# The order of each engine's work: from ranks weighed at build time to a written list

**Profiler page.** The page is one execution under the profiler, slowest core; times in us unless marked ns, Lnnn a source line. Parts: engine busy times, 40 slices in busy tenths (PEclk is TensorE's granted clock), DMA queues, the critical chain, the costliest instruction groups (busy, mean ns, idle before and its releaser), DMA issues.

```text
span 254.1 us, 6129 instructions; the slowest of 8 cores (251.8 to 254.1 us)
## 1 busy us (share of the span) xinstructions
PE 226.4 (89%) x2164; PEld 212.1 (83%) x2164; DVE 179.2 (71%) x674; ACT 187.6 (74%) x475; POOL 152.1 (60%) x187
## 2 busy tenths in 40 slices
PE   6698679966999999999999999999999989899770
PEld 6697569955899989998999999899889978798660
DVE  3258999888843552731384549999999989969674
ACT  2897996989989649879386867954976998965420
POOL 2798773788478976693257420443166965569522
PEclk9799759999799999999999999999999999999997
DMA  6994050272000140010000000000000000001002
GB/s 162 265 256 147 5 120 4 74 166 77 3 21 3 44 123 3 0 44 0 1 3 0 4 0 3 0 4 0 3 0 3 6 0 3 0 3 43 22 22 83
DMA packets 10654, 10.90 MB, mean 43 GB/s; under 512 B 768, under 2 KB 10496, under 8 KB 10496
## 3 DMA queue, kind: packets, MB, share of 16 engines
q1 hardware_dynamic: 10624, 10.50, 15.1%
HBM read 9.45 MB, written 1.05 MB: 41 GB/s over the span
## 4 chain that ended last, share of the span: by engine, by line
PE 35%; ACT 28%; DVE 15%; POOL 14%; issue 3%; DMA 3%; POOLq 0%; DVEq 0%; ACTq 0%
PE bank L751 19%; ACT e L1001 5%; PE bank L889 5%; DVE bank L1067 4%; ACT xn L973 3%; ACT p L1006 3%; PE bank L815 3%; POOL hT L734 2%; POOL rstd L690 2%; ACT xT L961 2%; ACT xn L982 2%; DVE p L1063 2%; PE bank L925 2%; DMA stage<-in_L_gnn_WcT 2%; POOL xT L724 2%
## 5 line engine op out<-in xcount | busy, mean ns | idle before, releaser
L1067 DVE CUSTOM_DVE_ANT_0 bank<-bank,bias 128x128 f32<-128x128 f32 x152 | 38.8, 326 | 14.5 <-PE bank L908 11.5
L1001 ACT ACTIVATE e<-bank,neg_max 128x128 f32<-128x128 f32 x128 | 35.7, 433 | 3.5 <-DVE neg_max L1067 3.5
L751 PE MATMUL bank<-xT,w_w 128*128 128x256 f32 x240 | 32.7, 286 | 1.3 <-DVE xT L1063 0.8
L724 POOL TENSOR_TENSOR xT<-xn,xT 128x512 fp32r<-128x512 f32 x20 | 25.7, 1290 | 9.9 <-ACT xT L961 9.9
L751 PEld LDWEIGHTS bank<-xT,w_w 128*128 128x128 f32 x240 | 29.7, 189 | 1.8 <-ACT p L1006 0.9
L751 PE MATMUL bank<-w_o,xT 128*128 128x256 f32 x192 | 28.8, 299 | 1.9 <-ACT xn L973 1.7
L689 POOL TENSOR_SCALAR var_eps<-mean_var 128x2 f32<-128x2 f32 x24 | 6.8, 283 | 39.1 <-DVE mean_var L1107 38.4
L751 PEld LDWEIGHTS bank<-w_o,xT 128*128 128x128 f32 x192 | 25.4, 197 | 2.7 <-issue 1.9
L718 POOL TENSOR_TENSOR x<-x,rows_all 128x512 f32<-128x512 f32 x16 | 20.6, 1288 | 9.2 <-PE bank L815 8.0
L889 PE MATMUL bank<-w_w,hT 128*128 128x256 f32 x192 | 25.7, 283 | 0.0
L751 PE MATMUL bank<-xT,w_q 128*128 128x256 f32 x144 | 25.1, 299 | 0.6 <-ACT xT L961 0.3
(11 more groups left out here) (95 smaller groups left out, 583.8 us busy)
## 6 DMA issues: line engine op xcount, KB each, us to landing
stage<-in_L_gnn_w SPq DMA_DIRECT2D x8, 256.0 KB, 3.6
rows_all<-in_rows SPq DMA_DIRECT2D x1, 1536.0 KB, 11.4
x<-in_x SPq DMA_DIRECT2D x4, 256.0 KB, 5.0
out<-x SPq DMA_DIRECT2D x4, 256.0 KB, 2.2
adj<-in_adj SPq DMA_DIRECT2D x4, 128.0 KB, 7.3
stage<-in_L_gnn_WcT SPq DMA_DIRECT2D x2, 256.0 KB, 3.5
stage<-in_L_gnn_Wo SPq DMA_DIRECT2D x2, 256.0 KB, 3.6
stage<-in_L_gnn_wq SPq DMA_DIRECT2D x1, 256.0 KB, 5.2
```

What stands on the lines that cost most here:

```text
L724: nc.gpsimd.tensor_tensor(xT[s][:, 1], full(s), xT[s][:, 0].bitcast(F32), ALU.subtract).then_inc(rest_ready.sem, 1)
L751: last = mm(dst, *pair, start=n == m == c == 0, stop=n == len(PAIRS) - 1 and c == C - 1, skip_group_check=True)
L1001: last = activation(e[:, item(s, l, i) % E_RING, g, :], by_block(u)[:, g], ACT.Exp, scale=-1.0, bias=neg_max[turn(s, l)][:, b, n:n + 1])
L1067: return V.tensor_tensor_reduce(out=scores, in0=scores, in1=mask, op0=ALU.add, op1=ALU.min, scale=-scale, scalar=GREATEST, accum_out=neg)
```

**Old kernel.**

- device time, slowest core, three runs: 257.87, 255.48, 257.55 us; median 257.55
- span of the profiled execution: 254.1 us (cores 251.8 to 254.1)
- TensorE busy: 226.4 us (89%)
- VectorE, ScalarE, GpSimd busy: 179.2, 187.6, 152.1 us
- TensorE idle from 76.2 to 228.7 us: 3.7 us
- filler matmuls (L790) on TensorE: 60, of them 34 in the first 25.4 us, 11.9 us in all
- granted TensorE clock, dies: 0.963 and 0.958

**Task.**

```python
def reference(x, adj, ...):
    x = L0(x, adj)   # layernorm, 8-head attention with bias 0.1*adj, + residual, layernorm, gelu MLP of width 1024, + residual
    x = L1(x, adj)   # twice: one head of width 128, softmax over edges, context @ Wc, layernorm(x + ctx)
    x = L2(x, adj)   # 8-head attention, output product, layernorm(x + h)
    x = L3(x, adj)   # one head of width 256, layernorm(x + out @ Wo + bo)
    return x
# masked scores are -inf (or -1e10) before the softmax; everything is float32
```

**Patch.** The rank, its tables and the choice among ready operations are gone. In their place stands a table `ORDER` with one list per engine, and `ordered()` runs a forward count: at each step the head of the engine whose next operation can start soonest is taken. Durations in `STEPS` are altered; the operations, their dependencies and the instructions of each are the same. Banks and fillers are derived as before, from the new start times.

```diff
-    "DVE": {"bias": (1325, 1405), "edges": (1430, 1500), "stats": (1066, 1090), "T_lo": (600, 130), "k_lo": (786, 450),
-            ... "mask": (953, 1090), ... "centre": (724, 800), "w_lo": (600, 682)},
-    "POOL": {"consts": (850, 980), "rstd": (1250, 1210), ... "affine": (2580, 2640), ... "h_lo": (1230, 390), ... "T_rest": (1230, 390)},
+    "DVE": {"bias": (1500, 1580), "edges": (1430, 1500), "stats": (960, 990), "T_lo": (600, 160), "k_lo": (786, 460),
+            ... "mask": (990, 1125), ... "centre": (790, 870), "w_lo": (600, 682)},
+    "POOL": {"consts": (850, 980), "rstd": (1650, 1620), ... "affine": (2620, 2700), ... "h_lo": (1240, 500), ... "T_rest": (1240, 640)},
-MOVED_FIRST = {("load", 0): 1050, ...}
+MOVED_FIRST = {("load", 0): 1700, ...}
-PATIENCE = 20
-SWITCH = 3000
-EARLIER = {...}
-EARLIER_IN = {...}
-EARLIER_AT = {...}
+ORDER = {
+    "SP":
+        "load.0.0 load.1.0 w_load.2.0 load_cols.0.0 load_adj.0.0 load.3.0 w_load.0.0 w_load.3.0 load_adj.2.0 w_load.1.0 load_adj.1.0 load.2.0 "
...
+    "PE":
+        "T.0.0 T.1.0 v.0.0 T.3.0 k.0.0 q.0.0 q.1.0 S.0.0 k.1.0 S.0.0.1 S.0.0.2 S.0.0.3 T.2.0 v.1.0 S.1.0 S.1.0.1 P.0.0 S.1.0.2 S.1.0.3 "
+        "P.0.0.1 q.2.0 O.0.0 P.0.0.2 P.0.0.3 O.0.0.1 k.2.0 O.0.0.2 O.0.0.3 v.2.0 S.2.0 S.2.0.1 S.2.0.2 P.1.0 T.0.0a S.2.0.3 P.1.0.1 P.1.0.2 "
...
+    "DVE":
+        "stats.0.0 stats.1.0 bias.0.0 stats.3.0 v_rest.0.0 stats.2.0 k_lo.0.0 bias.2.0 q_lo.0.0 bias.1.0 mask.0.0 mask.0.0.1 q_lo.1.0 "
+        "k_lo.1.0 mask.0.0.2 mask.0.0.3 v_rest.1.0 P_lo.0.0 mask.1.0.1 mask.1.0.2 P_lo.0.0.1 O_out.0.0 mask.1.0 P_lo.0.0.2 P_lo.0.0.3 "
+        "O_out.0.0.1 O_out.0.0.2 O_out.0.0.3 k_lo.2.0 mask.1.0.3 q_lo.2.0 P_lo.1.0 v_rest.2.0 mask.2.0 mask.2.0.2 o_add.0.0 stats.0.mid "
+        "P_lo.1.0.1 mask.2.0.1 P_lo.1.0.2 P_lo.1.0.3 O_out.1.0.1 O_out.1.0.2 O_out.1.0 mask.2.0.3 O_out.1.0.3 P_lo.2.0 P_lo.2.0.2 k_lo.3.0 "
+        "P_lo.2.0.1 O_out.2.0.1 O_out.2.0 bias.3.0 q_lo.3.0 P_lo.2.0.3 mask.3.0 mask.3.0.1 mask.3.0.2 o_add.1.0 stats.1.mid O_out.2.0.2 "
...
+    "POOL":
...
+        "add_row.3.3 norm.1.3 rstd.0.3 add_row.1.3 T_rest.1.3a affine.0.3 rstd.1.3 v_low.3.3 norm.2.3 affine.1.3 T_rest.2.3a norm.3.3 "
+        "add_row.0.4 rstd.2.3 T_rest.3.3a affine.2.3 rstd.3.3 add_row.1.4 affine.3.3 rstd.0.4 add_row.3.4 add_row.2.4 rstd.1.4 rstd.2.4 "
+        "rstd.3.4",
+}
-def earlier(op):
...
-    rank = {op: way[op] + earlier(op) for op in ops}
...
-        op = max((o for o in can if engine[o] == engine[lead] and soonest[o] <= limit),
-                 key=lambda o: (rank[o] - SWITCH * switch(o), -place[o]))
-        can.remove(op)
+    named = {token(op): op for op in after}
+    turns = {engine: [named[word] for word in words.split()] for engine, words in ORDER.items()}
...
+    while len(start) < len(after):
+        heads = [turns[e][at[e]] for e in HOP if at[e] < len(turns[e])]
+        op = min((o for o in heads if not missing[o]), key=soonest)
+        t = soonest(op)
+        if t >= never:
+            raise ValueError("no bank comes free")
+        at[engine[op]] += 1
```

More of the change, by code:

```diff
@@ L93 @@
             "P1_out": (270, 380), "u_out": (490, 600), "w_hi": (520, 630)},
-    "DVE": {"bias": (1325, 1405), "edges": (1430, 1500), "stats": (1066, 1090), "T_lo": (600, 130), "k_lo": (786, 450),
[L95 to L98, removed]
+    "DVE": {"bias": (1500, 1580), "edges": (1430, 1500), "stats": (960, 990), "T_lo": (600, 160), "k_lo": (786, 460),
+            "q_lo": (786, 150), "v_rest": (602, 680), "mask": (990, 1125), "P_lo": (598, 677), "O_out": (534, 612), "o_add": (790, 870),
+            "y_add": (609, 692), "mask1": (457, 595), "p_inv": (90, 150), "rescale": (792, 870), "centre": (790, 870), "w_lo": (600, 682)},
+    "POOL": {"consts": (850, 980), "rstd": (1650, 1620), "gate": (300, 270), "affine": (2620, 2700), "add_row": (1230, 1290),
+             "v_low": (1110, 1140), "norm": (1010, 1055), "h_lo": (1240, 500), "w_lo_pool": (1240, 1300), "T_rest": (1240, 640)},
 }
@@ L101 @@
 STEP = {name: step for steps in STEPS.values() for name, step in steps.items()}
-STEP_IN = {("T_full", "0"): (722, 825), ("T_full", "0m"): (722, 825), ("T_full", "0a"): (722, 825), ("T_full", "3a"): (722, 825),
+STEP_IN = {("T_full", "0"): (905, 1000), ("T_full", "0m"): (905, 1000), ("T_full", "0a"): (722, 825), ("T_full", "3a"): (722, 825),
            ("T_hi", "0"): (524, 630), ("T_hi", "0m"): (524, 630), ("T_hi", "0a"): (524, 630), ("T_hi", "3a"): (524, 630), ("T_hi", 3): (524, 630),
-           ("qk_out", 4): (490, 600), ("rstd", 1): (940, 890), ("rstd", 2): (940, 890), ("rstd", 4): (940, 890),
+           ("qk_out", 4): (490, 600), ("rstd", 1): (1010, 980), ("rstd", 2): (1010, 980), ("rstd", 4): (1010, 980),
            ("o_add", 0): (600, 680), ("o_add", 3): (600, 680), ("S1", 4): (888, 1053)}
 MOVED = {"load": 1500, "load_adj": 420, "load_cols": 250, "load_rows": 6000, "w_load": 780}
-MOVED_FIRST = {("load", 0): 1050, ("w_load", JOB["k0"]): 1600, ("w_load", JOB["q0"]): 1600}
+MOVED_FIRST = {("load", 0): 1700, ("w_load", JOB["k0"]): 1600, ("w_load", JOB["q0"]): 1600}
 HOP = {"SP": 100, "PE": 50, "ACT": 40, "DVE": 40, "POOL": 85}
@@ L132 @@
-EARLIER_IN = {(0, '0'): 479846, (0, '0a'): 112216, (0, '0m'): 578207, (0, '3a'): -912873, (0, 'mid'): 113519, (0, 0): 476889, (0, 1): 497727, (0, 2):
[6 rows of a table removed]
-EARLIER_AT = {('A', 1): -21216, ('A', 2): 49723, ('A', 4): -173224, ('O', 0): -15239, ('O', 3): -8183, ('O_out', 0): 716742, ('P', 0): -107870, ('P', 3):
[3 rows of a table removed]
[L143 to L165, removed]
-    595532, ('w_load', 10): -97399, ('w_load', 11): -100776, ('w_load', 13): 442, ('w_load', 14): -68639, ('w_load', 15): -11152, ('w_load',
-    16): -14057, ('w_load', 17): -23605, ('w_load', 3): -987, ('w_load', 4): -132809, ('w_load', 5): 63665, ('w_load', 6): -100551, ('w_load',
-    7): -15961, ('w_load', 8): -25982, ('w_load', 9): -79679, ('w_mm', 16): -141498, ('w_mm', 17): -232251, ('y', 0): 49971}
@@ L171 @@
+ORDER = {
[20 rows of a table added]
+    "ACT":
[21 rows of a table added]
+    "DVE":
[20 rows of a table added]
+    "POOL":
[12 rows of a table added]
+}
 TAKER = {"T": "T_lo", "k": "k_lo", "q": "q_lo", "v": "v_rest", "S": "exp", "P": "P_lo", "O": "O_out", "o": "o_add", "h": "gelu",
@@ L315, in step, with token @@
     return (*STEP_IN.get((name, l), STEP[name]), moved)
-def earlier(op):
-    name, s, l, _ = op
-    if in_stream(op):
-        return EARLIER.get(name, 0) + EARLIER_IN.get((s, l), 0) + EARLIER_AT.get((name, l), 0)
-    return EARLIER.get(name, 0) + EARLIER_IN.get(s, 0) + EARLIER_AT.get((name, s), 0)
+def token(op):
+    name, s, l, i = op
+    return f"{name}.{s}.{l}.{i}" if i else f"{name}.{s}.{l}"
 def ordered():
     after = graph()
-    ops = list(after)
-    place = {op: n for n, op in enumerate(ops)}
-    engine = {op: ENGINE[op[0]] for op in ops}
-    took = {op: step(op) for op in ops}
-    before = {op: [] for op in ops}
+    named = {token(op): op for op in after}
+    turns = {engine: [named[word] for word in words.split()] for engine, words in ORDER.items()}
+    assert all(ENGINE[op[0]] == engine for engine, ops in turns.items() for op in ops)
+    assert sorted(token(op) for ops in turns.values() for op in ops) == sorted(named)
+    engine = {op: ENGINE[op[0]] for op in after}
+    took = {op: step(op) for op in after}
+    before = {op: [] for op in after}
     for op, deps in after.items():
@@ L336, in ordered @@
             before[d].append(op)
-    way, todo = {}, {op: len(before[op]) for op in ops}
-    ends = [op for op in ops if not before[op]]
-    while ends:
-        op = ends.pop()
-        occupied, until, moved = took[op]
-        way[op] = max([occupied] + [until + moved + HOP[engine[b]] + way[b] for b in before[op]])
-        for d in after[op]:
-            todo[d] -= 1
-            if not todo[d]:
-                ends.append(d)
-    rank = {op: way[op] + earlier(op) for op in ops}
     missing = {op: len(deps) for op, deps in after.items()}
-    can = [op for op in ops if not missing[op]]
     free_at, start, end = dict.fromkeys(HOP, 0), {}, {}
-    ready = dict.fromkeys(ops, 0)
+    ready = dict.fromkeys(after, 0)
     port_free, pipe_free = {"DVE": 0, "POOL": 0}, 0
@@ L354, in ordered, with soonest @@
     free_at["PE"] = WARM
-    table, never = None, 1 << 29
-    def behind(t, name):
-        if name == "POOL":
+    table, never, at = None, 1 << 29, dict.fromkeys(HOP, 0)
+    def soonest(op):
+        t = max(free_at[engine[op]], ready[op])
+        if takes_bank(op) and (op[0] != "y" or op[3] == 0):
+            t = max(t, min(bank_free))
+        if op[0] not in SHARED:
+            return t
+        if SHARED[op[0]] == "POOL":
             return max(t, port_free["DVE"])
         return port_free["POOL"] + QUEUED if port_free["POOL"] > t else t
-    while can:
-        soonest = {}
-        for op in can:
-            t = max(free_at[engine[op]], ready[op])
```

(22 more changed lines are left out.)

**After the run.** The edit saved 5.4% of the run time.

The kernel with written lists takes 242.62 us (median of four runs, 242.39 to 243.12) against 257.0 us before: a ratio of 0.946, 95% interval 0.942 to 0.951.

A forecast was written before the change was run, and what follows sets the result against it. TensorE does the most work, busy 226.4 of 254.1 us, with waits at the head to fill. 257.55 - 2.2 (bias) - 2 (interleaving) - 1.5 (clock) = 251.85 us; expected 251.9 us, between 246.5 and 257.5.

The forecast's parts named there:

- Nothing is removed, both kernels run fixed programs, and only neighbours, fillers, banks and table loads can change.: Whole kernel: no product, transpose or copy goes and nothing is decided at run time; no size of its own.
- 2.2 us at the head, from a bias moved away: VectorE's chain at the start: bias.3.0 moves behind P_lo.2.0, so PE's 2.2 us wait on v's remainder is taken off.
- 2 us from better interleaving up to 76 us: 25.4 to 76.2 us: mixing the first two streams better takes an estimated 2 us of TensorE's 9.1 us idle.
- 1.5 us of lower-clock time: 25.4 to 76.2 us: a denser TensorE saves about 1.5 us of the time at the lower clock level.
- The gain can come only from the two early windows and the two ends: Gain only in 25.4:50.8, 50.8:76.2, start and end; TensorE idles only 3.7 us between 76.2 and 228.7.
- at the end it is nothing: End: add_row.1.4 still stands between rstd.3.3 and affine.3.3 in the new list, so no gain is counted.
- the chain of waits through GpSimd: End: apply, transpose, T_rest, affine, rstd, add_row, affine on GpSimd; nothing counted for it.
- its list of idle time: TensorE's 27.7 us idle by windows: 5.0, 4.2 and 4.9 us up to 76.2 us, 7.9 in the last 12.7.
- The other side: weight and bias work crowd on VectorE's and GpSimd's shared accesses: Head: crowding, and TensorE at the lower clock for longer, would give about 260.5 us; slower by over 1% 0.12.

**Why the prediction was wrong.**

The direction was right, the size was not: 5.7 us were forecast, 14.4 came. The main cause of the outcome is the order itself, which fills TensorE's waits in the first 76 us, keeps the streams better mixed behind it, and lets the four finish together: with the old lists put into the new kernel, new durations, banks and all, it took 255.99 us (ratio 0.995), so the order is worth about five of the 5.4 per cent. The forecast took its 5.7 us from the head alone and put everything behind 76 us at nothing; over half of the gain lies there. Point by point:

- *Nothing is removed, both kernels run fixed programs, and only neighbours, fillers, banks and table loads can change.* Right. Of the 14.2 us between the two spans of the slowest cores, 11.3 are less idle and filler time of TensorE (39.6 to 28.3 us), and 2.9 are less time on the same products.
- *2.2 us at the head, from a bias moved away, and 2 us from better interleaving up to 76 us.* The size came near, the first reason was wrong. Empty time of TensorE between 25.4 and 76.2 us fell by 5.5 us on the slowest cores (9.2 to 3.7) and by 3.5 in the median of eight cores (7.6 to 4.1), against 4.2 forecast. But the bias that stood in the chain at 21.8 us was that of the second stream, and it still stands in front of the first masks, so the 2.2 us were right by luck. It got shorter, from 3.6 to 1.4 us between its first start and its last end, as GpSimd did no work between 20.2 and 23.9 us. The larger part, as the timelines show it, is that VectorE no longer computes the masks of two streams in one run of 8 us before it serves the first softmax block, and that q and k products and the MLP of other streams stand in the waits. No run separated these. With this head alone, fitted to the rest of the old order, the kernel took 250.26 us, against 255.15 for the old head with the same fitting: 4.9 us, clock included, where the forecast had 5.7.
- *1.5 us of lower-clock time.* Near for the head and too small for the whole: in the pair of fitted kernels the time on products fell by 2.1 us, and between the kernels before and after by 2.9 us on the slowest cores and 5.7 in the median. How much of it is clock was not isolated. From how spans go with clocks among cores of the same kernel, 2.6 to 4.4 us is an estimate. A run with one wait filled had the full clock for longer there and gained nothing clear of noise (ratio 0.997, 0.993 to 1.001).
- *The gain can come only from the two early windows and the two ends, and at the end it is nothing.* This is the step that failed. For the end, the forecast followed the chain of waits through GpSimd, saw the same kind of operation ahead of the last affine in the new list, and counted nothing; its list of idle time also passed over 1.9 us between 228.7 and 241.4 us. But the length of the end was not set in that neighbourhood: before, the streams finish one after another, stores issued over 19.5 us, and the last one waits alone, with no other stream's work left for TensorE. After, the stores fall within 6.2 us, and the empty time from 203 us on fell from 15.1 to 9.0 us. With only the order of about the last 28 us put back, the kernel took 246.55 us, 3.9 more. The middle was not empty of gain either, though TensorE idles for only about 2 us there in both: the new head in front of the old order from about 115 us on took 250.26 us, and with the new order kept up to those last 28 us it took 246.55, another 3.7 us. In the medians of the eight cores this went with 1.3 us less empty time between 76 and 203 us, 1.4 less behind it, and 2.2 less time on products.
- *The other side: weight and bias work crowd on VectorE's and GpSimd's shared accesses.* It did not happen. The same 674 VectorE instructions took 176.4 us instead of 179.2, and the bias shows how: it no longer meets GpSimd's work, though the first instruction of another bias still took 1.31 us on the slowest core. The Trainium skill, in "GPSIMD Engine Reference", section Specifications, says that GpSimd's SBUF interfaces are shared with VectorE, with contention for VectorE instructions in a two-port mode or with two SBUF inputs. The trace agrees that the two contend: the same instruction that makes the bias took 1.38 us beside a busy GpSimd and 0.29 us beside an idle one. Which of the two conditions it met is not shown.

The parts do not add up freely. The old rest behind the new head, joined without refitting, took 257.76 us: 7.9 us of fillers and idle time at the joint ate all of it. The new rest behind the old head took 251.28 us. Read one after another, the kernels go 257.0 (before), 255.99 (new durations), 255.15 (and a stretch behind the head fitted anew), 250.26 (and the new head), 246.55 (and the new order up to the last 28 us), 242.62 (and the new end). So about 5 us belong to the head, about 8 to the order behind it, about 1 to the durations. Each size holds beside its neighbours only, and the last step is 3.9 us by the times but nearer 2 by the ratios to the kernel before.

**What to carry to other kernels.**

Judge the room in an order by all the empty time of the bound engine, idle and filler time together and stretch by stretch, not by one wait of the chain; 39.6 us of it stood here beside a busy share of 89%. Look at all cores: the slowest core of each kernel put the fall in time on products at 2.9 us, the median of eight at 5.7. Look at when the independent streams finish: if their last stores are far apart, the last stream runs without company. Here the order of the last 28 us decided that, so the cure lies ahead of the last chain of one stream, in how the work of all streams is mixed there. And measure a part of an order only with its seams refitted, beside a control with the same fitting.

**What the runs showed of the hardware.**

- In the windows of these traces TensorE's granted clock stands at two levels, 1.2 and 2.4 GHz (0.50 and 1.00), or between them where a window holds both. In the kernel before it fell after the waits at 24 to 29 us (0.60 in 28:32, 0.50 in 32:36); with the first wait filled it held 1.00 until 32 us on the slowest core and then fell to 0.54, after waits of 1.1, 0.4 and 0.4 us. The Trainium skill, "TensorE: Matmul & The Clock Gate", Part 1, says that the throttled clock is the default and activity releases it; that the fall came after idle time in both traces agrees.
- Of eight cores with the same program, some stayed longer at the lower level than others: after the change, spans run from 235.0 us at 0.991 to 239.9 us at 0.968. In each of the four executions of that kernel the slowest core was the one with the lowest clock of its eight, and the slowest core is the metric.
- A VectorE instruction on 128x256 elements took 0.29 us with GpSimd idle and 1.38 us with GpSimd in a 1.3 us operation, about that operation's length. On each of the eight cores one bias instruction of the kernel before took 1.37 to 1.38 us, and none of the kernel after over 0.30 us.
